# Second feed-forward: the expert output rows are gathered in two halves, and their mixes lie between the shared tiles

## The chip, the cores and the metric

The program runs on one core of one Trainium2 chip. The metric is the device time of one execution in microseconds (us). The program is one launch; host work is not counted. Engine names as in the profile: PE (TensorE), ACT (ScalarE), DVE (VectorE), POOL (GpSimd), SP (SyncE, which here only issues transfers).

## The reference, cut to what matters

Four layers are added one after the other to `x` of shape (8, 512, 128): attention with a relative bias, the feed-forward below, attention without bias, and the same feed-forward (same weights) again. Only the feed-forward matters for the change:

```python
logits = xf @ gate_w + gate_b                     # 4096 tokens, 8 experts
top_w, top_i = jax.lax.top_k(logits, 2)
gw = jax.nn.softmax(top_w, axis=-1)
combine = (gw[:, :, None] * one_hot(top_i, 8)).sum(axis=1)
for e in range(8):
    h = gelu(xf @ w1[e] + b1[e])
    out = out + combine[:, e:e + 1] * (h @ w2[e] + b2[e])
shared = gelu(xf @ ws1 + bs1) @ ws2 + bs2
return out + shared
```

Each token so goes to two different experts and to the shared one. The drawn inputs (seed 0) fix how many tokens each expert gets. First feed-forward: 807, 628, 2194, 784, 1446, 1404, 471, 458. Second: 685, 516, 1654, 640, 1648, 1866, 665, 518. Cut into tiles of 512 tokens that is 2, 2, 5, 2, 3, 3, 1, 1 tiles (19) in the first, and 2, 2, 4, 2, 4, 4, 2, 2 tiles (22) in the second, where experts 0 to 6 have 20.

## The kernel before

The four layers are four blocks of one program, named in the profile by a prefix: `a` (attention), `f` (first feed-forward), `m` (attention), `g` (second feed-forward). `f` and `g` are both made by `ffn`; `g` is the call with `early=False` and `out` given. Engines run their own instruction lists and meet only at semaphores.

**Routing.** `choose`, `place` and `hots` (DVE) with `ranks` and `order` (PE) give each of the 8192 (token, expert) pairs a slot; slots are grouped by expert in tiles of 512, and there are always 23 tiles (`ROUTED`). `index` holds, for each slot, the row of its token in `x_rows`; an empty slot gets the constant `MID` (2048). `slotu` holds, for each token, its two slots, the better expert's first, and `share` the two weights. `index_made` (L1614, L1616) writes `slotu` and `index`.

**Routed tiles.** For tile j, POOL gathers 512 token rows with four indirect DMAs (`gather_x`, L1236) into one of three buffers `xg`; so the gather of tile j waits until PE has turned tile j-3. PE turns the rows (`turn_gathered`), and computes the hidden layer (`hidden`, 12 matmuls) and the output (`output`, 12 matmuls) of the tile before it; every operand is split in a high and a low part, made by ACT (`rounded`, L1434) and DVE (`split`, L1584 the high part, L1586 the low part). `act_rounds` says which of the four hidden quarters ACT rounds: 0 and 2, DVE the others. PE turns the output back, DVE copies it (`bring_back`, L1599, tile `yrow`), and SP stores it to `y_rows` (`store_rows`, L1178). SP also loads each tile's weights (512 KB twice, L1165, L1169) and bias (L1174), by an expert number it reads from memory (L1160). Two semaphores, `y_stored0` and `y_stored1`, count the stores of even and odd tiles.

**Shared tiles.** The shared expert has eight tiles of 512 tokens, one for each batch entry b. In `f` they come before the routed tiles (`early`), and POOL makes their low parts (`low_of_shared`, L1257), some of them behind `gather_x`. In `g` they come after: tiles 0 to 22 are routed, 23 to 30 shared. `bring_back` adds a shared tile to the residual `resid` (L1594).

**The end of `g`.** After its 92 gathers of `x_rows`, POOL waits until all 23 tiles are stored, and then gathers for each block b of 512 tokens the rows of both experts, eight indirect DMAs (`gather_y`, L1251), into one of three buffers `yg`. `mix(b)` on DVE multiplies each with its `share` and adds it to `resid` (L1608, eight instructions for a block). Blocks 0 to 3 are mixed behind the tiles 27 to 30, blocks 4 to 7 after the last tile. SP stores a block when it is mixed (L1207).

In `f`, nothing is gathered from `y_rows`: layer `m` does it, with the `slotu` and `share` that `f` left.

```python
            def gather_y(b):
                if b == 0:
                    for par in range(2):
                        pool.wait_ge(s[f"y_stored{par}"], 16 * ((ROUTED + 1 - par) // 2))
```

The order on DVE ahead of the first routed tile is `shares()` and then `low_part(routed_at)`, the low part of that tile's input; PE's `hidden` waits for it. On POOL the order in `f` is `gather_x(0)`, `low_of_shared(6)`, `gather_x(1)`, `low_of_shared(7)`, then `gather_x(2)` and on.

## Time and profile before

| | us |
|---|---|
| median of 3 runs | 1541.83 (1538.89 to 1542.16) |
| the profiled execution | 1543.84 |
| its span (first to last instruction) | 1542.1 |
| PE busy | 1180.5 (77%) |
| DVE busy | 1029.4 (67%) |
| ACT busy | 832.2 (54%) |
| POOL busy | 686.7 (45%) |

`f` runs from about 493 to 751 us of the span, `g` from about 1238 to its end. No engine is busy throughout, so what a change is worth has to be read in its own stage: which engine, or which wait, sets the end there. Rows of the profile below read: start us, duration us, engine, line, operation, written tile <- read tiles; in square brackets the idle time of the engine before it and what ended it.

### The profile page before, as it was taken

The numbers are of one execution on the slowest core, as the hardware profiler recorded it, in microseconds if no ns is written. First come the engines' busy times: TensorE is split into PE (matmuls) and PEld (weight loads), VectorE is DVE, ScalarE is ACT, GpSimd is POOL, SyncE is SP. The second block draws the span as 40 slices with busy tenths as digits, with TensorE's granted clock in tenths as the row PEclk, the third lists the DMA queues.
The fourth block names the chain that finished last, engine by engine and source line by source line (L and its number), as shares of the span: only waits on it lengthen the run. The fifth ranks groups of instructions, "written<-read, shape, count | busy, mean of one in ns | idle before, by whom it ended". The sixth has DMA issues, their size and how long they took to land. (4 is left out here: it accounts for less than half of the span.)

```text
span 1542.1 us, 28070 instructions
## 1 busy us (share of the span) xinstructions
PE 1180.5 (77%) x9712; PEld 765.8 (50%) x9830; DVE 1029.4 (67%) x3397; ACT 832.2 (54%) x1644; POOL 686.7 (45%) x791
## 2 busy tenths in 40 slices
PE   1269999999984789997325789999998526999970
PEld 0124555555443567886212445555555325887850
DVE  5577887788722945765366878788884174776772
ACT  2116766666562766775111556776766325776740
POOL 4113554554213446771256544344421227773276
PEclk9969999999996898999756999999999757999985
DMA  4733344443202206998234133322220035888222
GB/s 99 118 58 87 93 125 125 112 131 110 53 30 80 78 22 163 257 219 185 70 83 98 41 69 79 75 65 62 63 58 24 21 137 124 249 247 208 76 78 73
DMA packets 107498, 159.88 MB, mean 104 GB/s; under 512 B 22358, under 2 KB 77206, under 8 KB 104086
## 3 DMA queue, kind: packets, MB, share of 16 engines
q1 hardware_dynamic: 96220, 136.81, 32.1%
q0 software_dynamic: 9984, 20.47, 7.5%
q8 instruction: 79, 1.29, 0.4%
q10 hardware_dynamic: 1152, 0.79, 0.3%
q14 instruction: 63, 0.52, 0.1%
HBM read 111.82 MB, written 46.19 MB: 102 GB/s over the span
## 5 line engine op out<-in xcount | busy, mean ns | idle before, releaser
L930 DVE CUSTOM_DVE_ANT_0 a_row_ps<-a_row_ps,a_rowbias 128x512 f32<-128x512 f32 (+3 forms) x512 | 234.7, 525 | 74.9 <-PE a_row_ps L680 44.5
L930 DVE CUSTOM_DVE_ANT_0 m_row_ps<-m_row_ps,m_rowmask 128x512 f32<-128x512 f32 (+3 forms) x512 | 233.9, 526 | 57.8 <-PE m_row_ps L680 31.0
L806 ACT ACTIVATE a_prob<-a_col_ps 128x512 f32<-128x512 f32 (+1 forms) x384 | 174.4, 528 | 84.7 <-PE a_col_ps L268 82.6
L806 ACT ACTIVATE m_prob<-m_col_ps 128x512 f32<-128x512 f32 (+1 forms) x384 | 174.3, 527 | 75.6 <-PE m_col_ps L313 74.1
L680 PE MATMUL m_row_ps<-m_ks,m_qs 128*128 128x384 bf16 (+3 forms) x496 | 112.0, 320 | 56.7 <-DVE m_rowmax L930 28.4
L680 PE MATMUL a_row_ps<-a_ks,a_qs 128*128 128x384 bf16 (+3 forms) x492 | 104.4, 320 | 56.8 <-DVE a_rowmax L930 28.8
L1586 DVE TENSOR_TENSOR f_hl<-f_hid,f_hh 128x512 fp32r<-128x512 f32 x124 | 92.3, 769 | 66.1 <-ACT f_hh L1434 64.5
L1236 POOL DMA_INDIRECT f_xg<-x_rows,f_index x92 | 100.6, 1094 | 62.1 <-PE f_turn_ps L1321 31.3
L1236 POOL DMA_INDIRECT g_xg<-x_rows,g_index x92 | 98.8, 1074 | 42.2 <-issue 23.5
L1586 DVE TENSOR_TENSOR g_hl<-g_hid,g_hh 128x512 fp32r<-128x512 f32 x124 | 83.9, 695 | 45.7 <-ACT g_hh L1434 43.5
L694 PE MATMUL m_col_ps<-m_qs,m_ks 128*128 128x384 bf16 (+3 forms) x481 | 95.1, 303 | 20.5 <-DMA m_qs<-maxima 9.1
L694 PE MATMUL a_col_ps<-a_qs,a_ks 128*128 128x384 bf16 (+3 forms) x461 | 87.9, 298 | 19.3 <-DMA a_qs<-maxima 9.7
L680 PEld LDWEIGHTS m_row_ps<-m_ks,m_qs 128*128 128x128 bf16 x512 | 43.9, 101 | 111.2 <-DVE m_rowmax L930 69.4
L680 PEld LDWEIGHTS a_row_ps<-a_ks,a_qs 128*128 128x128 bf16 x512 | 41.4, 99 | 109.5 <-DVE a_rowmax L930 54.0
L651 POOL DMA_INDIRECT m_yg<-y_rows,slotu x64 | 63.6, 993 | 64.5 <-POOLq L85 46.2
L1251 POOL DMA_INDIRECT g_yg<-y_rows,slotu x64 | 62.8, 981 | 65.3 <-DMA y_rows<-g_yrow 46.1
L712 PE MATMUL a_out_ps<-a_prob,a_vaug 128*32 128x512 f32 (+3 forms) x1024 | 78.8, 450 | 1.3 <-ACT a_prob L806 1.3
L712 PE MATMUL m_out_ps<-m_prob,m_vaug 128*32 128x512 f32 (+3 forms) x1024 | 77.2, 443 | 1.3 <-ACT m_prob L806 1.3
L694 PEld LDWEIGHTS m_col_ps<-m_qs,m_ks 128*128 128x128 bf16 x512 | 44.8, 100 | 66.2 <-ACT m_prob L806 31.8
L694 PEld LDWEIGHTS a_col_ps<-a_qs,a_ks 128*128 128x128 bf16 x512 | 45.4, 100 | 58.8 <-ACT a_prob L806 22.4
L930 DVE DVE_READ_ACCUMULATOR2_ANT m_rowmax<- 128x1 f32 x512 | 73.5, 143 | 0.0
L930 DVE DVE_READ_ACCUMULATOR2_ANT a_rowmax<- 128x1 f32 x512 | 73.3, 143 | 0.0
(380 smaller groups left out, 2931.8 us busy)
## 6 DMA issues: line engine op xcount, KB each, us to landing
f_w<-w_halves SPq DMA_DIRECT2D x46, 512.0 KB
g_w<-w_halves SPq DMA_DIRECT2D x46, 512.0 KB, 5.1
w_halves<-a_pair SPq DMA_DIRECT2D x18, 512.0 KB, 3.4
qk_parts<-a_qkp SPq DMA_DIRECT2D x48, 128.0 KB, 2.2
qk_parts<-m_qkp SPq DMA_DIRECT2D x48, 128.0 KB
y_rows<-f_yrow SPq DMA_DIRECT2D x23, 256.0 KB, 4.9
y_rows<-g_yrow SPq DMA_DIRECT2D x23, 256.0 KB, 5.6
a_pair<-in_whole SPq DMA_DIRECT2D x18, 256.0 KB, 2.7
```

The costliest lines, as they stand in the source:

```text
L651: nc.gpsimd.indirect_dma_start(out=yg[:, n % YG, r, k, :], out_offset=None, in_=yrows, in_offset=bass.IndirectOffsetOnAxis(ap=slotu[:, at: ...
L680: ins = nc.tensor.matmul(row_ps[i][:, col:col + width], qs[par][:, h, P * blk:P * (blk + 1)], ks[par][:, h, 0:width], start=True, stop=True)
L694: nc.tensor.matmul(col_ps[i][:, col:col + width], ks[par][:, h, P * blk:P * (blk + 1)], qs[par][:, h, P * blk:P * blk + width], start=(n = ...
L712: ins = nc.tensor.matmul(out_ps[32 * t:32 * (t + 1), q0:SEQ], vaug[par][:, j, h, :], prob[PBUF[h]][:, pcol:pcol + SEQ - q0], start=(j == 0 ...
L806: nc.scalar.activation(prob[PBUF[h]][:, SEQ * i:SEQ * i + width], col_ps[i][:, 0:width], ACT.Exp).then_inc(s["exp_done"], 1)
L930: ins = nc.vector.tensor_tensor_reduce(row_ps[i][:, col:col + width], row_ps[i][:, col:col + width], bias, 1.0, MASK, ALU.add, ALU.max, ro ...
L1236: nc.gpsimd.indirect_dma_start(out=xg[i % 3][:, k, :], out_offset=None, in_=gate.rows, in_offset=bass.IndirectOffsetOnAxis(ap=index[:, n:n ...
L1251: nc.gpsimd.indirect_dma_start(out=yg[b % 3][:, r, k, :], out_offset=None, in_=yrows, in_offset=bass.IndirectOffsetOnAxis(ap=slotu[:, n:n ...
L1586: nc.vector.tensor_tensor(hl[i % 2][:, k, :], hid[k][:], hh[i % 2][:, k, :].bitcast(F32), ALU.subtract).then_inc(s["h_split"], 1)
```

## The change

Five things in `ffn`, which so apply to `f` as well where they are not in a branch for `out`:

1. `xg` has eight buffers in place of three: the gather of tile j waits for the turn of tile j-8. The room for them, and for a `yg` that holds all eight blocks with both rows, comes from laying `yg` over the routing tiles (`room`).
2. `slotu` is sorted: the lower slot of a token first (`ordered`), and `share` is exchanged to match (`lower`, `upper`, `part`). Two more DVE instructions in `index_made`, seven more in `shares`. A token's two experts differ, so its lower slot never belongs to expert 7.
3. `tiles_stored` (only in `g`) works out how many even and odd tiles there are up to expert 6, and up to expert 7. POOL reads these numbers into a register and waits for so many stores: first for the 32 gathers of lower rows of all blocks, then for the 32 of upper rows.
4. A mix is now a half (b, r) of four instructions, in the order of `MIXES`: two to three halves behind each of the tiles 25 to 30, the last three after the last tile.
5. In shared tiles of `g`, ACT rounds quarters 0, 1 and 2, DVE only quarter 3.

```diff
--- before.py
+++ after.py
...
+XG = 8
...
-        lowhot = c.sb("lowhot", [P, 2 * NBLK, P], F16)
-        highhot = c.sb("highhot", [P, 2 * NBLK, SLOTB], F16)
-        highid = c.sb("highid", [P, 2 * NBLK, SLOTB], F16)
+
+        room = c.sb("room", [P, NBLK * (P + 2 * SLOTB)])
+        at_high, at_id = NBLK * P, NBLK * (P + SLOTB)
+        lowhot = room[:, 0:at_high].bitcast(F16).rearrange("p (n l) -> p n l", l=P)
+        highhot = room[:, at_high:at_id].bitcast(F16).rearrange("p (n h) -> p n h", h=SLOTB)
+        highid = room[:, at_id:].bitcast(F16).rearrange("p (n h) -> p n h", h=SLOTB)
...
 
-        xg = [c.sb(f"xg{i}", [P, KB, D]) for i in range(3)]
+        xg = [c.sb(f"xg{i}", [P, KB, D]) for i in range(XG)]
...
-        yg = [c.sb(f"yg{i}", [P, 2, KB, D]) for i in range(3)] if out is not None else None
+        yg = room[:, 0:2 * NBLK * D].rearrange("p (b r k d) -> p b r k d", b=NB, r=2, k=KB)
...
@@ -1133,12 +1141,20 @@
 
         def act_rounds(i):
 
-            return (0, 1, 2, 3) if early and is_shared(i) else (0, 2)
+            return ((0, 1, 2, 3) if early else (0, 1, 2)) if is_shared(i) else (0, 2)
 
...
+
+        MIXES = {2: [(0, 0), (1, 0)], 3: [(2, 0), (3, 0)], 4: [(4, 0), (5, 0)], 5: [(6, 0), (7, 0), (0, 1)],
+                 6: [(1, 1), (2, 1)], 7: [(3, 1), (4, 1)], 8: [(5, 1), (6, 1), (7, 1)]}
+        MIX_ORDER = [m for at in sorted(MIXES) for m in MIXES[at]]
+
+        def mixes_at(i):
+
+            return MIXES.get(i - ROUTED, [])
 
...
-                    sp.wait_ge(s["mixed"], 2 * b + 2)
+                    sp.wait_ge(s["mixed"], MIX_ORDER.index((b, 1)) + 1)
                     sp.dma_start(rows[:, blocks(b), :], resid[:, blocks(b), :]).then_inc(s["out_stored"], 16)
                 sp.wait_ge(s["out_stored"], 16 * NB)
 
@@ -1229,28 +1245,29 @@
             def gather_x(i):
                 if i == 0:
                     pool.wait_ge(s["index_ready"], 1)
-                if i >= 3:
-                    pool.wait_ge(s["xg_turned"], i - 2)
+                if i >= XG:
+                    pool.wait_ge(s["xg_turned"], i - XG + 1)
                 for k in range(KB):
                     n = KB * i + k
                     nc.gpsimd.indirect_dma_start(
-                        out=xg[i % 3][:, k, :], out_offset=None, in_=gate.rows,
-                        in_offset=bass.IndirectOffsetOnAxis(ap=index[:, n:n + 1], axis=0)).then_inc(s[f"xg{i % 3}_full"], 16)
-
-            def gather_y(b):
+                        out=xg[i % XG][:, k, :], out_offset=None, in_=gate.rows,
+                        in_offset=bass.IndirectOffsetOnAxis(ap=index[:, n:n + 1], axis=0)).then_inc(s[f"xg{i % XG}_full"], 16)
+
+            def gather_y(b, r):
                 if b == 0:
+
                     for par in range(2):
-                        pool.wait_ge(s[f"y_stored{par}"], 16 * ((ROUTED + 1 - par) // 2))
-                    pool.wait_ge(s["slots_ready"], 1)
-                if b >= 3:
-                    pool.wait_ge(s["mixed"], 2 * (b - 2))
-                    pool.wait_ge(s[f"yg{b % 3}_full"], 16 * 2 * KB * (b // 3))
-                for r in range(2):
-                    for k in range(KB):
-                        n = r * NBLK + KB * b + k
-                        nc.gpsimd.indirect_dma_start(
-                            out=yg[b % 3][:, r, k, :], out_offset=None, in_=yrows,
-                            in_offset=bass.IndirectOffsetOnAxis(ap=slotu[:, n:n + 1], axis=0)).then_inc(s[f"yg{b % 3}_full"], 16)
+                        least = SEQ * NB // SEQ // 2 if r == 0 else SEQ * NB // SEQ
+                        tiles = pool.value_load(storedi[0:1, r, par:par + 1], min_val=16 * least,
+                                                max_val=16 * ((ROUTED + 1) // 2))
+                        pool.wait_ge(s[f"y_stored{par}"], tiles)
+                        pool.sem_inc(s["rows_awaited"], 1)
+                for k in range(KB):
+                    n = r * NBLK + KB * b + k
+                    nc.gpsimd.indirect_dma_start(
+                        out=yg[:, b, r, k, :], out_offset=None, in_=yrows,
+                        in_offset=bass.IndirectOffsetOnAxis(ap=slotu[:, n:n + 1], axis=0)).then_inc(
+                        s[f"{('low', 'high')[r]}_rows_full{b}"], 16)
 
...
             for j in range(2 if early else 0, ROUTED):
                 gather_x(j)
             if out is not None:
-                for b in range(NB):
-                    gather_y(b)
+                pool.wait_ge(s["slots_ready"], 1)
+                for r in range(2):
+                    for b in range(NB):
+                        gather_y(b, r)
 
...
 
+            def tiles_stored():
+
+                link(nc.vector.tensor_scalar(stored[:, :, 0], end_of[:, E - 2:E], 1.0, None, ALU.add))
+                link(nc.vector.tensor_copy(stored[:, :, 1], end_of[:, E - 2:E]))
+                link(nc.vector.tensor_copy(storedi[:], stored[:]))
+                link(nc.vector.tensor_scalar(storedi[:], storedi[:], 1, None, ALU.logical_shift_right))
+                link(nc.vector.tensor_scalar(storedi[:], storedi[:], 4, None, ALU.logical_shift_left))
+
             def shares():
+
                 dve.wait_ge(s["ratio_ready"], 2)
                 link(nc.vector.tensor_scalar(wsum[:], ratio[:], 1.0, None, ALU.add))
-                link(nc.vector.reciprocal(share[:, 0], wsum[:]))
-                link(nc.vector.tensor_tensor(share[:, 1], ratio[:], share[:, 0], ALU.mult))
+                link(nc.vector.reciprocal(first_share[:, 0], wsum[:]))
+                link(nc.vector.tensor_tensor(first_share[:, 1], ratio[:], first_share[:, 0], ALU.mult))
+                both = slot[:].rearrange("p (r n) -> p r n", r=2)
+                nc.vector.tensor_tensor(lower[:], both[:, 0], both[:, 1], ALU.is_lt)
+                link(nc.vector.tensor_tensor(upper[:], both[:, 0], both[:, 1], ALU.is_ge))
+                for r, mine in enumerate((lower, upper)):
+                    nc.vector.tensor_tensor(part[:, r, 0], first_share[:, 0], mine[:], ALU.mult)
+                    ins = nc.vector.tensor_tensor(part[:, r, 1], first_share[:, 1], (upper, lower)[r][:], ALU.mult)
+                link(ins)
+                link(nc.vector.tensor_tensor(share[:], part[:, :, 0], part[:, :, 1], ALU.add))
 
...
 
-            def mix(b):
-
-                dve.wait_ge(s["shared_added"], b + 1)
-                dve.wait_ge(s[f"yg{b % 3}_full"], 16 * 2 * KB * uses_of(b, 3))
-                for r in range(2):
-                    for k in range(KB):
-                        n = KB * b + k
-                        ins = nc.vector.scalar_tensor_tensor(resid[:, n, :], yg[b % 3][:, r, k, :], share[:, r, n:n + 1],
-                                                             resid[:, n, :], ALU.mult, ALU.add)
-                    ins.then_inc(s["mixed"], 1)
-                    dve.wait_ge(s["mixed"], 2 * b + r + 1)
+            mixes = [0]
+
+            def mix(b, r, added):
+
+                if added:
+                    dve.wait_ge(s["shared_added"], b + 1)
+                dve.wait_ge(s[f"{('low', 'high')[r]}_rows_full{b}"], 16 * KB)
+                for k in range(KB):
+                    n = KB * b + k
+                    ins = nc.vector.scalar_tensor_tensor(resid[:, n, :], yg[:, b, r, k, :], share[:, r, n:n + 1],
+                                                         resid[:, n, :], ALU.mult, ALU.add)
+                ins.then_inc(s["mixed"], 1)
+                mixes[0] += 1
+                dve.wait_ge(s["mixed"], mixes[0])
 
             def index_made():
-                nc.vector.tensor_copy(slotu[:], slot[:]).then_inc(s["slots_ready"], 1)
+                both = slot[:].rearrange("p (r n) -> p r n", r=2)
+                nc.vector.tensor_tensor(ordered[:, 0], both[:, 0], both[:, 1], ALU.min)
+                link(nc.vector.tensor_tensor(ordered[:, 1], both[:, 0], both[:, 1], ALU.max))
+                nc.vector.tensor_copy(slotu[:].rearrange("p (r n) -> p r n", r=2), ordered[:]).then_inc(s["slots_ready"], 1)
                 dve.wait_ge(s["order_full"], 1)
                 nc.vector.tensor_scalar(index[:], order_ps, float(MID), None, ALU.add).then_inc(s["index_ready"], 1)
 
@@ -1639,9 +1681,10 @@
                     tile(i)
                 bring_back(NB - 2)
                 bring_back(NB - 1)
+            if out is not None:
+                tiles_stored()
             shares()
             low_part(routed_at)
-            MIXES = {ROUTED + 4 + b: b for b in range(4)} if out is not None else {}
             for i in range(routed_at, TILES):
                 tile_low = i + 1 if i > routed_at else None
                 if tile_low is not None and tile_low < TILES:
@@ -1649,13 +1692,14 @@
                 tile(i)
                 if i == routed_at:
                     low_part(i + 1)
-                if i in MIXES:
-                    mix(MIXES[i])
+                if out is not None:
+                    for b, r in mixes_at(i):
+                        mix(b, r, i >= ROUTED + b + 2)
             bring_back(TILES - 2)
             bring_back(TILES - 1)
             if out is not None:
-                for b in range(len(MIXES), NB):
-                    mix(b)
+                for b, r in mixes_at(TILES):
+                    mix(b, r, True)
```

Where instructions move. On POOL, at the end of `g`, first the kernel before (`g_yg` are the gathered expert rows):

```order
L1263 TENSOR_TENSOR g_highid<-g_highhot,g_token 128x1472 x2
L1236 DMA g_xg<-x_rows,g_index 128x128 x92
L1251 DMA g_yg<-y_rows,slotu 128x128 x64
L1062 UNCONDITIONAL_BRANCH
```

and the changed one (`g_room` holds the gathered rows, `g_storedi` the counts of stores):

```order
L1280 TENSOR_TENSOR g_room<-g_room,g_token 128x1472 x2
L1252 DMA g_xg<-x_rows,g_index 128x128 x92
L1261 TENSOR_LOAD g_storedi
L1261 ISA x2
L1261 TENSOR_LOAD g_storedi
L1261 ISA x2
L1267 DMA g_room<-y_rows,slotu 128x128 x32
L1261 TENSOR_LOAD g_storedi
L1261 ISA x2
L1261 TENSOR_LOAD g_storedi
L1261 ISA x2
L1267 DMA g_room<-y_rows,slotu 128x128 x32
```

The 64 gathers stay, cut in two by two register loads each.

On DVE, the last shared tile (30) and the end of `g`, before:

```order
L1594 TENSOR_TENSOR resid<-g_back_ps,resid 128x512
L1608 SCALAR_TENSOR_TENSOR resid<-g_yg,share,resid 128x128 x8
L1586 TENSOR_TENSOR g_hl<-g_hid,g_hh 128x512
L1584 CAST g_hh<-g_hid 128x512
L1586 TENSOR_TENSOR g_hl<-g_hid,g_hh 128x512 x2
L1584 CAST g_hh<-g_hid 128x512
L1586 TENSOR_TENSOR g_hl<-g_hid,g_hh 128x512
L1594 TENSOR_TENSOR resid<-g_back_ps,resid 128x512
L1608 SCALAR_TENSOR_TENSOR resid<-g_yg,share,resid 128x128 x8
L1594 TENSOR_TENSOR resid<-g_back_ps,resid 128x512 x2
L1608 SCALAR_TENSOR_TENSOR resid<-g_yg,share,resid 128x128 x32
```

and the same place in the changed kernel:

```order
L1630 TENSOR_TENSOR resid<-g_back_ps,resid 128x512
L1646 SCALAR_TENSOR_TENSOR resid<-g_room,share,resid 128x128 x8
L1622 TENSOR_TENSOR g_hl<-g_hid,g_hh 128x512 x3
L1620 CAST g_hh<-g_hid 128x512
L1622 TENSOR_TENSOR g_hl<-g_hid,g_hh 128x512
L1630 TENSOR_TENSOR resid<-g_back_ps,resid 128x512
L1646 SCALAR_TENSOR_TENSOR resid<-g_room,share,resid 128x128 x8
L1630 TENSOR_TENSOR resid<-g_back_ps,resid 128x512 x2
L1646 SCALAR_TENSOR_TENSOR resid<-g_room,share,resid 128x128 x12
```

After the last tile 12 mix instructions are left where there were 32, and each shared tile has one CAST on DVE in place of two.

On DVE ahead of the first routed tile, the changed kernel in `g` (in `f` the same; before, the low part `g_xl` followed on the first of these rows):

```order
L1596 TENSOR_TENSOR g_first_share<-g_ratio,g_first_share 128x32
L1598 TENSOR_TENSOR g_lower<-g_slot 128x32
L1599 TENSOR_TENSOR g_upper<-g_slot 128x32
L1601 TENSOR_TENSOR g_part<-g_first_share,g_lower 128x32
L1602 TENSOR_TENSOR g_part<-g_first_share,g_upper 128x32
L1601 TENSOR_TENSOR g_part<-g_first_share,g_upper 128x32
L1602 TENSOR_TENSOR g_part<-g_first_share,g_lower 128x32
L1604 TENSOR_TENSOR share<-g_part 128x64
L1611 TENSOR_TENSOR g_xl<-g_turn_ps,g_xh 128x512
```

Seven new instructions stand ahead of the first routed tile's low part. In `g` the five of `tiles_stored` come ahead of them too. Two more, of `ordered`, stand ahead of `index` in both.

## Rows read from the trace of the kernel before

**Rows 1.** The page: the span.
```profile
span 1542.1 us, 28070 instructions
```

**Rows 2.** The chain of waits, end of `g`: start us, us, what.
```profile
1450.84 2.28 DMA y_rows<-g_yrow
...
1453.37 0.94 POOL g_yg L1251
...
1488.23 0.94 POOL g_yg L1251
...
1534.42 2.49 DMA g_yg<-y_rows,slotu
```

**Rows 3.** The gathers of expert rows: duration min/median/max in ns, first and last start.
```profile
L1251 POOL DMA_INDIRECT g_yg<-y_rows,slotu x64: 938/944/1421, 1453.4 to 1534.4; - x64
```

**Rows 4.** Timeline of SP, `g`: stores of tile 0, tile 15, and tiles 19 to 22.
```profile
1306.66 0.39 SPq L1178 DMA_DIRECT2D y_rows<-g_yrow  x1
...
1402.67 0.39 SPq L1178 DMA_DIRECT2D y_rows<-g_yrow  x1
...
1432.78 18.41 SPq L1178 DMA_DIRECT2D y_rows<-g_yrow  x4
```

**Rows 5.** Timeline of DVE, end of `g`: mixes of blocks 1 and 7.
```profile
1487.12 2.31 DVE L1608 SCALAR_TENSOR_TENSOR resid<-g_yg,share,resid 128x128 f32<-128x128 f32 x8 [3.35 <-DMA g_yg<-y_rows,slotu]
...
1537.03 2.31 DVE L1608 SCALAR_TENSOR_TENSOR resid<-g_yg,share,resid 128x128 f32<-128x128 f32 x8 [7.72 <-DMA g_yg<-y_rows,slotu]
```

**Rows 6.** Register loads by SP: duration min/median/max in ns.
```profile
L1160 SPq TENSOR_LOAD <-g_experti x23: 263/266/686, 1250.0 to 1422.4; - x23
```

**Rows 7.** Timeline of DVE and PE, first feed-forward, ahead of the first routed tile.
```profile
577.05 0.19 DVE L1568 TENSOR_TENSOR share<-f_ratio,share 128x32 f32<-128x32 f32 x1
577.27 0.69 DVE L1575 TENSOR_TENSOR f_xl<-f_turn_ps,f_xh 128x512 fp32r<-128x512 f32 x1
...
578.07 0.58 PE L1345 MATMUL f_hid_ps<-f_xh,f_w 128*128 128x512 f32 x1 [1.82 <-issue]
```

**Rows 8.** Timeline of DVE, POOL, PE, first feed-forward: index and shared tile 6.
```profile
548.46 0.19 DVE L1614 CAST slotu<-f_slot 128x64 uint32<-128x64 f32 x1
548.56 0.25 DVE L1616 TENSOR_SCALAR f_index<-f_route_ps 128x92 uint32<-128x92 f32 x1
...
554.25 1.27 POOL L1257 TENSOR_TENSOR f_xl<-f_xnT,f_xh 128x512 fp32r<-128x512 f32 x1
...
555.62 0.77 PE L1345 MATMUL f_hid_ps<-f_xh,f_shared_w 128*128 128x512 f32 x1 [4.33 <-issue]
```

**Rows 9.** Timeline of DVE, `g`: index, and the first routed tile's low part.
```profile
1272.62 0.25 DVE L1616 TENSOR_SCALAR g_index<-g_route_ps 128x92 uint32<-128x92 f32 x1 [2.44 <-PE g_route_ps L1311]
...
1281.47 0.69 DVE L1575 TENSOR_TENSOR g_xl<-g_turn_ps,g_xh 128x512 fp32r<-128x512 f32 x1 [7.89 <-ACT g_xh L1428]
```

**Rows 10.** Timeline of POOL, `g`: first, gated, stretched and last-but-three of the token gathers.
```profile
1273.17 1.12 POOL L1236 DMA_INDIRECT g_xg<-x_rows,g_index  x1 [6.84 <-DVE g_index L1616]
...
1319.25 0.94 POOL L1236 DMA_INDIRECT g_xg<-x_rows,g_index  x1 [0.85 <-PE g_turn_ps L1321]
...
1321.74 1.39 POOL L1236 DMA_INDIRECT g_xg<-x_rows,g_index  x1 [0.30 <-issue]
...
1402.62 0.94 POOL L1236 DMA_INDIRECT g_xg<-x_rows,g_index  x1 [0.86 <-PE g_turn_ps L1321]
```

**Rows 11.** Busy time by stretch, `g`: PE, PEld, DVE, ACT, POOL, granted clock, DMA share, GB/s.
```profile
1306.00:1318.00 12.00, 12.00 (x59) 9.85 (x58) 8.72 (x17) 8.74 (x16) 9.16 (x10) 1.00 0.81 228
...
1455.00:1460.00 5.00, 5.00 (x25) 4.04 (x25) 3.69 (x7) 4.28 (x8) 3.81 (x4) 1.00 0.21 56
1490.00:1495.00 5.00, 4.65 (x11) 3.65 (x12) 3.69 (x7) 0.00 (x0) 3.78 (x5) 0.50 0.42 107
```

**Rows 12.** Timeline of ACT, first feed-forward: outputs of tiles 14 and 19, and a bias wait.
```profile
684.53 0.69 ACT L1462 ACTIVATE f_outT<-f_out_ps,f_bias 128x512 f32<-128x512 f32 x1 [1.28 <-PE f_out_ps L1359]
...
700.26 1.26 ACT L1452 ACTIVATE f_hid<-f_hid_ps,f_bias 128x512 f32<-128x512 f32 x2 [6.70 <-DMA f_bias<-in_bias]
...
728.15 0.69 ACT L1462 ACTIVATE f_outT<-f_out_ps,f_bias 128x512 f32<-128x512 f32 x1 [1.28 <-PE f_out_ps L1359]
```

More of the change, by code:

```diff
@@ L1316, in turn_gathered @@
             def turn_gathered(j):
-                pe.wait_ge(s[f"xg{j % 3}_full"], 16 * KB * uses_of(j, 3))
+                pe.wait_ge(s[f"xg{j % XG}_full"], 16 * KB * uses_of(j, XG))
                 if j > 0:
```

12 lines of the change are left out of this document (8 added, 4 removed).

## The prediction

> **What bounds the kernel now.** I read the page first, for the span [rows 1], then the chain of waits from its end backwards, since only its last stage can tell what the second feed-forward costs. The chain ends in POOL: after the last expert tile is stored (2.28 us to land, and 0.25 us more) 64 gathers follow each other from 1453.37 to 1534.42, and each gather row is fed by the one before it [rows 2]. That is 81.05 us for 63 steps, 1.287 each; a gather itself takes 0.94 us [rows 3], and 0.30 us lie between two. The timeline of DVE shows the other side: it waits for gathers before each mix, 3.35 us already at block 1 and 7.72 us at block 7 [rows 5]. So from 1453 on the end is set by when POOL may start and by 64 times its pace. PE's shared tiles lie under it.
>
> The timeline of SP gives the start. Stores of tile 0 and 15 are 96.01 us apart, 6.40 a tile. From tile 15 to 19 it is 30.11 us, 4.5 more than four tiles, and from 19 to 22 it is 18.06, 6.02 each [rows 2, 4]. Before, POOL waits for tile 22.
>
> **The change part by part.**
>
> *Start of the gathers.* Experts 0 to 6 fill 20 tiles (token counts), so the lower rows need tile 19. Its store is issued at 1432.78 [rows 4]; with the same 2.28 and 0.25 us the gathers start at 1435.31 in place of 1453.37: **-18.06**. POOL has long finished with token rows by then: the last four gathers start at 1402.62 before [rows 10] and go earlier now.
>
> *Their pace.* All 64 remain. The upper half follows at about 1477, when tile 21 (issued near 1445) is in. I take 81.05 us again: **0**. The least is 63 steps of 1.25, 2.3 us less; the excess comes from gathers stretched from 0.94 to 1.39 [rows 10], some six of them. If twelve were stretched it would be 2.4 us more. A mix does not stretch them: a gather beside eight mix instructions takes 0.94 [rows 2, 5]. The Trainium skill (SBUF — State Buffer, section Who interferes with whom) says that a DVE instruction with two SBUF inputs, as a mix has, and a GpSimd instruction that reads SBUF hold each other up. By it the 60 mix instructions that now lie beside gathers, in place of 56, would add an estimated 4 x 0.29 = 1.2 us to the sum. The row does not show it.
>
> *Register loads.* Four, each with two checks. The first two pass while POOL is idle and waits for stores. The other two stand between the halves. SP's load takes 0.266 us, at most 0.686 [rows 6]; two are 0.5 to 1.4, and with their checks I take **+0.8**, near the median. The Trainium skill (DMA: Bandwidth & Descriptors, section Latency and other measured facts) puts a tensor_load at no less than about 600 ns; by it the term would be an estimated 1.5 with the checks, 0.7 more in the sum. The row stands at less than half of 600 ns, and decides.
>
> *The last mix.* After the last gather, DVE had eight instructions, 2.31 us [rows 5]; now four, with the other half long done: **-1.15**.
>
> *Mixes between shared tiles, and the CAST moved to ACT.* In 5 us of shared tiles DVE is busy 3.69 and ACT 4.28, PE 5.00 [rows 11]; per tile of 6.02 that is 4.4 on DVE. Less one CAST and with two half mixes of 1.16 it is about 6.3, so each tile may slip 0.3 us. From tile 28 on DVE waits for rows instead: the last upper gather of block b is number 36 + 4b, so it starts at 1435.31 + 0.8 + (35 + 4b) x 1.287, and its rows are there 2.6 us later [rows 2, 5]: 1484 for block 0, 1494 for block 2, 1504 for block 4. Tile 30 is split in between, its rows are brought back near 1508, and the last mix begins near 1520. Cover of about 9 us: **0**. ACT's 0.5 us for one more quarter also fits in its idle 0.7 of 5 us.
>
> *First feed-forward, shares.* Seven more DVE instructions stand ahead of the first routed low part. There the low part starts 0.22 us after the start of the product before it, and PE waits for it, 1.82 us [rows 7]: no cover. Chained steps cost 0.22, unchained 0.10 [rows 7, 8]: 0.10 + 0.22 + 3 x 0.10 + 0.22 + 0.22 = **+1.1**.
>
> *First feed-forward, index.* Two more instructions, 0.10 + 0.22, ahead of the index. POOL's low part of shared tile 6 stands behind the first gather, and PE has waited 4.33 us for it [rows 8]: **+0.3**. In the second feed-forward the same lies in DVE's wait of 2.44 us, and twelve more chained steps (2.6 us) in its wait of 7.89 us [rows 9]: 0.
>
> *Eight buffers for token rows.* In the second feed-forward the gathers run at 1.25 us each from 1273.17 [rows 10], 5.0 a tile against PE's 6.4, so they no longer stop at 1319 and end near 1390. In the first, tiles 3 to 7 are gathered under the shared tiles, and then the gate is again one tile per turn. POOL gains nothing that anyone waits for. The price is traffic beside the weights, and for it there is a row: from 1306 to 1318 the gathers already ran at their full pace, and PE was busy 12.00 of 12.00 us [rows 11]. So **0**. What does change place is the slow stretch of the empty slots: they all gather the same token row. In the first feed-forward tiles 19 to 22 are empty; ACT waits up to 6.70 us for a bias then, and five tiles take 43.62 us in place of 32.0, 11.6 lost [rows 12]. In the second, tiles 21 and 22 are (nearly) empty and 4.5 are lost [rows 4]. Now the same gathers come five tiles (or 18 us) earlier, beside the same weight loads; I leave both losses. Bounds: one or both fade (-4.5, at most -16), or each empty tile costs half as much again (+2 to +8).
>
> *Sum:* -18.06 + 0.8 - 1.15 + 1.1 + 0.3 = -17.0. The profiled execution took 1543.84 (1.7 around its span [rows 1]): 1526.8. The median of the runs is 2.0 lower, 1541.83; against it the sum gives **1524.8 us**.
>
> **The rivals.**
>
> *Slower: the free-running gathers delay the weights.* With the gate opened, the gathers' share of the DMA engines grows by a quarter beside 1 MB of weights per tile, and the DMA share is 0.81 at that pace [rows 11]. If the bias or weight came late, every tile would be late, as in the stretch where five tiles lost 11.6 us, 2.3 each [rows 12]. Some 13 tiles in the second feed-forward and 7 in the first run beside gathers that were gated before: 20 x 2.3 = 46, so 1571. It decides from 0.85 us per tile, where the 17.0 are gone. Against it: PE without a gap at full pace. 5%.
>
> *The shared tiles end last.* Three waits of DVE (tiles 28 to 30) leave PE idle, and after such a wait the granted clock was 0.50 [rows 11], 1.2 of 2.4 GHz. A shared tile of 6.02 would take 12. Three of them add 18 to a chain that ends at 1508 with 9 to spare: 1534 for all three; PE idles only on part of each, so about 1530. 7%.
>
> *The lower half does not start early.* If the counted tiles were all used ones, or the rows of expert 7 were among the lower, POOL would wait for tile 21 or 22: start 12 or 18 us later, 1537 or 1543 (no change). The code and the counts speak against it. 5%.
>
> *The slow stretch fades*, since token rows come before the busiest time: 4 to 12 us less, 1521 to 1513. For it: a deeper ring lets late rows wait unseen. Against: the rows that waited are for weights and biases, not token rows. 13%.
>
> **How the numbers follow.** Forecast 70%, slow stretch fades 13%, shared tiles last 7%, weights delayed 5%, no early start 5%. A measurement here tells 0.2%, 3 us, from nothing. Faster takes the first three and half of the smaller misses: 0.93; within 0.2%: 0.03; slower: 0.04. The forecast's own bounds are about -4 (pace, run-to-run) and +5 (loads, pace, empty tiles). The range takes in part of the third and most of the second case: 1517 to 1532.
>
> **What would show it.** Right: the first gather of expert rows near 1437 (1435.3 plus the 1.4 of the first feed-forward), the last near 1519; the first mixes without a wait, those of upper rows with waits of 2 to 5 us, on DVE; about 12 mix instructions after the last tile; the chain of waits still ending in POOL's gathers. In the first feed-forward a longer PE wait ahead of the first routed tile, 2.9 in place of 1.82. Wrong: PE or DVE at the end of the chain; gaps of PE at 1320 to 1390; token gathers that end later than 1400; a span of the first feed-forward changed by more than 3 us.

## The result, and the profile after

The changed kernel takes 1526.39 us (median of 6 runs, 1522.56 to 1531.91); the kernel before took 1540.49 in its six. The ratio is 0.9909, 95% interval 0.9885 to 0.9933: **14.1 us faster**, at least 10.3 and at most 17.7. The forecast was 1524.8.

The profiled execution after is the shortest of its six, 1522.56. It lies 21.3 below the profiled one of before, so the two traces have to be compared stage by stage. The columns are the span, the first layer up to the last store of token rows (`x_rows<-a_gx`), from there to the first weight of layer `m`, the same without what the slow stretch costs, from `m` to the first token gather of `g`, from there to the first gather of expert rows, the 63 steps of those gathers, the last mix, and what follows it:

```
         span   a      f       f, less lost  m..g    to gather  pace   mix   tail
before  1542.1  484.5  266.32  254.77        522.36  180.20     81.05  4.92  2.76
after   1520.8  479.6  264.61  255.83        523.62  163.41     80.80  3.69  5.02
```

16.8 of the 21.3 us lie where they were forecast, ahead of the gathers of expert rows. 4.9 lie in layer `a`, where nothing was changed (its end lies between 479.7 and 487.4 us in the twelve profiles of this study). In the tail 2.3 us were lost that the forecast does not have. Spans are printed to 0.1 us, so a tail is good to 0.05.

The chain of waits of the kernel after, at the end of `g` (start us, us, what):

```profile
1427.26 3.26 DMA y_rows<-g_yrow
...
1431.29 1.05 POOL g_room L1267
...
1512.09 2.43 DMA g_room<-y_rows,slotu
1514.64 1.14 DVE resid L1646 x4
```

It is the chain of [rows 2] with another start: the store at its head is tile 19's, not tile 22's. The same end in the timelines of SP and POOL:

```profile
1427.26 0.38 SPq L1194 DMA_DIRECT2D y_rows<-g_yrow  x1
...
1431.29 1.05 POOL L1267 DMA_INDIRECT g_room<-y_rows,slotu  x1 [45.08 <-DMA y_rows<-g_yrow]
...
1472.00 0.94 POOL L1267 DMA_INDIRECT g_room<-y_rows,slotu  x1 [0.30 <-issue]
1473.25 0.94 POOL L1267 DMA_INDIRECT g_room<-y_rows,slotu  x1 [0.30 <-issue]
```

From the store's issue to the first gather it is 4.03 us (3.26 to land, 0.77 more), against 2.53 in [rows 2]. The upper half begins at 1473.25, one ordinary step of 1.25 after the lower half's last (the 32nd gather, 1472.00): the register loads between them show no gap at all. POOL's loads (duration min/median/max in ns, first and last start):

```profile
L1261 POOLq TENSOR_LOAD <-g_storedi x4: 283/293/516, 1370.9 to 1458.5; - x4
```

The two loads of the upper half took 0.28 us each, and the later of them began at 1458.5, some 15 us before the gather that they stand ahead of: POOL's queue of instructions runs that far ahead of its gathers. The timeline of DVE, mixes of `g`:

```profile
1451.82 2.32 DVE L1646 SCALAR_TENSOR_TENSOR resid<-g_room,share,resid 128x128 f32<-128x128 f32 x8
...
1471.21 1.13 DVE L1646 SCALAR_TENSOR_TENSOR resid<-g_room,share,resid 128x128 f32<-128x128 f32 x4
1474.57 1.14 DVE L1646 SCALAR_TENSOR_TENSOR resid<-g_room,share,resid 128x128 f32<-128x128 f32 x4 [2.23 <-DMA g_room<-y_rows,slotu]
...
1504.59 1.14 DVE L1646 SCALAR_TENSOR_TENSOR resid<-g_room,share,resid 128x128 f32<-128x128 f32 x4 [0.66 <-DMA g_room<-y_rows,slotu]
1509.73 1.14 DVE L1646 SCALAR_TENSOR_TENSOR resid<-g_room,share,resid 128x128 f32<-128x128 f32 x4 [4.00 <-DMA g_room<-y_rows,slotu]
1514.64 1.14 DVE L1646 SCALAR_TENSOR_TENSOR resid<-g_room,share,resid 128x128 f32<-128x128 f32 x4 [3.77 <-DMA g_room<-y_rows,slotu]
```

Of the eight halves with lower rows, seven find their rows there when DVE comes, and the eighth (1474.57) waits 2.2 us. Seven of the eight upper halves wait, 0.7 to 4.0 us each. Busy time by stretch, `g` (columns as in [rows 11]):

```profile
1320.00:1390.00 70.00, 70.00 (x349) 58.13 (x348) 51.60 (x89) 52.14 (x89) 50.37 (x53) 1.00 0.93 244
...
1490.00:1495.00 5.00, 3.40 (x9) 2.73 (x10) 4.49 (x9) 0.00 (x0) 3.78 (x5) 0.66 0.39 109
```

With the gate opened PE still has no gap from 1320 to 1390, at a DMA share of 0.93. The shared tiles near the end run with gaps and at a mean granted clock of 0.66, and end in time all the same. SP's waits (in total, times, longest):

```profile
SPq L1063 <- PEq L1063: 2.7, 2, 2.5
```

Before, the same line read "0.3, 2, 0.2". The name in this row is not the cause. PE's queue, which it names, was done at 1503.2. The last instructions of the engines all start at 1520.8, so they wait for one another there, and what counts is which engine's list ended last. Each list closes with an instruction DRAIN (line 1063 after, 1062 before; duration min/median/max in ns, first and last start). After the change:

```profile
L1063 POOLq DRAIN  x1: 22662/22662/22662, 1498.0 to 1498.0; - x1
L1063 PEldq DRAIN  x1: 1117/1117/1117, 1502.1 to 1502.1; - x1
L1063 SPq DRAIN  x1: 7/7/7, 1518.3 to 1518.3; - x1
```

and before:

```profile
L1062 POOLq DRAIN  x1: 20897/20897/20897, 1520.4 to 1520.4; - x1
L1062 SPq DRAIN  x1: 7/7/7, 1541.9 to 1541.9; - x1
```

POOL's DRAIN ended at 1520.6, 8.5 us after the start of the last gather; before at 1541.3, 6.9 after it. SP's list ends when the last block of the output has landed: at 1541.9 before, 0.6 us behind POOL, but at 1518.3 after, 2.3 us ahead of POOL. So after the change POOL's DRAIN sets the tail.

In the first feed-forward the slow stretch has moved. The timeline of ACT, outputs of tiles 11 to 14 and one of four waits for a bias:

```profile
661.52 0.69 ACT L1481 ACTIVATE f_outT<-f_out_ps,f_bias 128x512 f32<-128x512 f32 x1 [0.55 <-PE f_out_ps L1378]
...
672.00 1.27 ACT L1471 ACTIVATE f_hid<-f_hid_ps,f_bias 128x512 f32<-128x512 f32 x2 [8.96 <-DMA f_bias<-in_bias]
675.32 0.71 ACT L1481 ACTIVATE f_outT<-f_out_ps,f_bias 128x512 f32<-128x512 f32 x1
684.55 0.71 ACT L1481 ACTIVATE f_outT<-f_out_ps,f_bias 128x512 f32<-128x512 f32 x1
689.55 0.69 ACT L1481 ACTIVATE f_outT<-f_out_ps,f_bias 128x512 f32<-128x512 f32 x1 [0.47 <-PE f_out_ps L1378]
```

Three tiles take 28.0 us in place of 19.2: 8.8 lost, against 11.6 in [rows 12], where it began at tile 14. Counted from the last store of token rows it begins at 181.9 us, before at 200.0.

### The profile page after: what moved, and what is told of

It is laid out like the page before. It is cut to its first block and busy times, and to the rows that moved or that the text cites. A ratio compares the mean times of both kernels' runs of the same rounds, so it can differ in the third digit from the quotient of the medians.

```text
span 1520.8 us, 28101 instructions
## 1 busy us (share of the span) xinstructions
PE 1173.3 (77%) x9712; PEld 763.0 (50%) x9830; DVE 1029.5 (68%) x3412; ACT 835.2 (55%) x1652; POOL 669.0 (44%) x791
## 5 line engine op out<-in xcount | busy, mean ns | idle before, releaser
L695 PE MATMUL m_col_ps<-m_qs,m_ks 128*128 128x384 bf16 (+3 forms) x481 | 94.4, 300 | 22.5 <-DMA m_qs<-maxima 9.5
L1252 POOL DMA_INDIRECT f_xg<-x_rows,f_index x92 | 90.6, 985 | 38.7 <-issue 26.8
L1252 POOL DMA_INDIRECT g_xg<-x_rows,g_index x92 | 90.6, 985 | 34.6 <-issue 27.4
L1267 POOL DMA_INDIRECT g_room<-y_rows,slotu x64 | 62.5, 977 | 64.3 <-DMA y_rows<-g_yrow 45.1
L713 PE MATMUL a_out_ps<-a_prob,a_vaug 128*32 128x512 f32 (+3 forms) x1024 | 75.5, 435 | 1.3 <-ACT a_prob L807 1.3
L1471 ACT ACTIVATE f_hid<-f_hid_ps,f_bias 128x512 f32<-128x512 f32 x92 | 59.8, 692 | 22.7 <-DMA f_bias<-in_bias 14.9
```

Source lines behind the costliest of these rows:

```text
L695: nc.tensor.matmul(col_ps[i][:, col:col + width], ks[par][:, h, P * blk:P * (blk + 1)], qs[par][:, h, P * blk:P * blk + width], start=(n = ...
L713: ins = nc.tensor.matmul(out_ps[32 * t:32 * (t + 1), q0:SEQ], vaug[par][:, j, h, :], prob[PBUF[h]][:, pcol:pcol + SEQ - q0], start=(j == 0 ...
L1252: nc.gpsimd.indirect_dma_start(out=xg[i % XG][:, k, :], out_offset=None, in_=gate.rows, in_offset=bass.IndirectOffsetOnAxis(ap=index[:, n: ...
L1267: nc.gpsimd.indirect_dma_start(out=yg[:, b, r, k, :], out_offset=None, in_=yrows, in_offset=bass.IndirectOffsetOnAxis(ap=slotu[:, n:n + 1] ...
L1471: nc.scalar.activation(hid[k][:], hid_ps[k][:], ACT.Gelu, bias=bias_of(i)[:, k:k + 1]).then_inc(s["gelu_done"], 1)
```

## The experiments

Each kernel was timed in five rounds beside the kernel before. Medians differ by some 4 us between batches (the kernel before had 1539.3, 1543.9 and 1542.4 in the three), so the ratios are what is compared. "Lost" is what the outputs of routed tiles take beyond 6.41 us a tile, in the profiled run.

```
                   us      ratio  95% interval    lost f   g  to gather  tail
three buffers     1524.6  0.9886  0.9862-0.9909   12.95 6.68   168.29    3.37
wait for all      1543.8  1.0019  1.0003-1.0035   14.89 3.27   180.35    5.06
before + eight    1542.2  1.0015  1.0000-1.0031   11.46 4.26   181.22    3.83
mixes last        1528.3  0.9922  0.9898-0.9946   10.86 3.83   163.82    5.02
constant counts   1528.9  0.9918  0.9893-0.9944   14.33 4.07   164.90    4.84
shares later      1528.3  0.9905  0.9880-0.9929   13.39 4.50   164.26    4.81
rows spread       1514.6  0.9829  0.9802-0.9856    0.02 0.13   159.91    5.02
spread + later    1510.9  0.9789  0.9763-0.9815    0.00 0.00   161.78    4.93
before + spread   1522.8  0.9877  0.9854-0.9899    0.00 0.00   175.61    2.74
spread + three    1511.7  0.9798  0.9770-0.9825    0.00 0.00   159.72    3.30
```

**Three buffers for token rows**, the rest of the change kept.

```diff
-XG = 8
+XG = 3
```

> The changed kernel with three buffers for the token rows in place of eight; all else as changed. Theory (the gain is the earlier start of the expert-row gathers): 14 us below the kernel before, as the changed kernel, within 2 us; first expert-row gather about 160 us after the first token gather of g, since the last token gather starts near 130 us after it, long before. Rival (the eight buffers let the slow stretch of the empty tiles fade, 3 us of it in f): 3 to 5 us slower than the changed kernel, about 1530. The loss in the slow stretch of f (steps between outputs of neighbouring tiles above 6.41 us) is then 11.6 as in the kernel before, against 8.8 in the profile of the changed one.

0.9886, so the eight buffers bring nothing; the interval overlaps that of the change. The losses of the slow stretch are there with three too, 12.95 us in `f` where 11.6 was expected. The first gather of expert rows comes 168.29 us after the first token gather, not 160: 6.7 us are lost in the slow stretch of `g`, and tile 19's store takes 6.1 us from its issue to the first gather.

**Wait for all tiles**: both halves wait for the last store, as before the change, the split, mixes and buffers kept.

```diff
-                        tiles = pool.value_load(storedi[0:1, r, par:par + 1], min_val=16 * least,
-                                                max_val=16 * ((ROUTED + 1) // 2))
-                        pool.wait_ge(s[f"y_stored{par}"], tiles)
-                        pool.sem_inc(s["rows_awaited"], 1)
+                        pool.wait_ge(s[f"y_stored{par}"], 16 * ((ROUTED + 1 - par) // 2))
```

> The changed kernel, but POOL waits for the stores of all 23 tiles ahead of the first half (constants, no register). Theory: the first expert-row gather comes 18 us later, and the end with it: about 1543 to 1545, 17 us above the changed kernel, 2 to 3 above the kernel before (the steps in f stay, the last mix is still shorter). Rival (the gain comes from mixes in halves between the tiles or from ACT's third quarter): it stays at about 1527.

1.0019: the whole gain is gone. The timeline of POOL, its first gather of expert rows:

```profile
1455.88 1.05 POOL L1263 DMA_INDIRECT g_room<-y_rows,slotu  x1 [60.44 <-DMA y_rows<-g_yrow]
```

That is 180.35 us after the first token gather, where before it was 180.20. The gain comes from the earlier start, and the rest of the change on its own is worth nothing or a little less (0.5 to 5.4 us slower by the interval).

**Eight buffers in the kernel before**, with `room` laid over the one-hot matrices as in the change.

```diff
-        xg = [c.sb(f"xg{i}", [P, KB, D]) for i in range(3)]
+        xg = [c.sb(f"xg{i}", [P, KB, D]) for i in range(XG)]
...
-                if i >= 3:
-                    pool.wait_ge(s["xg_turned"], i - 2)
+                if i >= XG:
+                    pool.wait_ge(s["xg_turned"], i - XG + 1)
```

> The kernel before with eight buffers for the token rows and nothing else. Theory: 0, 1540, within 2 us; PE without gaps between tiles where the gathers run free. Rival that the slow stretch fades: 3 to 5 us faster, 1536. Rival that free-running gathers delay the weights: slower by 3 us or more, 1544 and up.

1.0015, 0 to 4.8 us slower: no gain from this side either. 1.1 us of it is the tail: POOL's DRAIN ends 8.5 us after the start of the last gather here too.

**Mixes last**: none between the shared tiles.

```diff
-        MIXES = {2: [(0, 0), (1, 0)], 3: [(2, 0), (3, 0)], 4: [(4, 0), (5, 0)], 5: [(6, 0), (7, 0), (0, 1)],
-                 6: [(1, 1), (2, 1)], 7: [(3, 1), (4, 1)], 8: [(5, 1), (6, 1), (7, 1)]}
+        MIXES = {8: [(b, r) for r in range(2) for b in range(NB)]}
```

> The changed kernel with all 16 half mixes behind the last tile, lower halves first. Theory (the end is set by POOL's gathers, mixes lie under them): the same as the changed kernel, within 1 us, 1526; DVE is done with the shared tiles near 1490 of the span, eight lower halves take 9.3 us, then it waits for each upper half. Rival (without mixes between tiles DVE becomes the end): about 9 us slower, 1535.

0.9922 against 0.9909. POOL's pace sets the end and DVE catches up under it, wherever the mixes stand.

**Constant counts** in place of those that POOL loads.

```diff
-                        tiles = pool.value_load(storedi[0:1, r, par:par + 1], min_val=16 * least,
-                                                max_val=16 * ((ROUTED + 1) // 2))
-                        pool.wait_ge(s[f"y_stored{par}"], tiles)
-                        pool.sem_inc(s["rows_awaited"], 1)
+                        pool.wait_ge(s[f"y_stored{par}"], 16 * (10, 11)[r])
```

> The changed kernel, but POOL waits for 20 and 22 stored tiles by constants (right for the drawn tokens) and reads no register. Theory: the two loads between the halves cost nothing, as the trace of the changed kernel has no gap there; ahead of the first gather the 0.77 us from landing to first gather go back to 0.25: 0 to -1 us against the changed kernel, 1525 to 1526. Rival (register waits cost 3 us, the part of the forecast that is missing): 1523.

0.9918: the loads cost nothing that can be measured, as the step of 1.25 us to 1473.25 says too. One part of the expectation failed: with constants it is still 0.77 us from the landing of tile 19's store to the first gather (4.48 to land, 5.25 in all). So these 0.5 us above the 0.25 of [rows 2] are not the register loads; what they are stays open.

**Shares later**: in `f` the low part of the first routed tile is made ahead of the shares, and the index ahead of the ordered slots.

```diff
-            shares()
             low_part(routed_at)
+            shares()
```

> The changed kernel with the sorting of slots behind the index, and the shares behind the first routed low part, in both feed-forwards. Theory: PE's waits in f go back from 4.99 and 2.93 us to 4.33 and below 1.82: -1.4 to -2 us, 1524.5. Rival (these steps are not on the path): 0.

0.9905, no difference that these runs can tell. The traces can, a little. From the last shared output to the first routed one it is 22.00 us after the change, 22.11 with rows spread and 22.16 with three buffers besides; it is 21.05 and 20.99 in the two kernels with shares later. PE's two waits went back from 4.99 and 2.93 us to 4.33 and 1.50, as the theory had them; of these 2.1 us about 1 reaches the first routed output, under the scatter of a median.

**Rows spread.** A wholly empty tile gathers rows 0 to 511 in place of 512 times row 2048, the row of token 2048 (one of the expectations below calls it a row of zeros, which it is not). Empty slots of tiles that are partly filled keep that one row. This changes which tokens the empty tiles compute, and nobody reads their output.

```diff
+                nc.vector.tensor_scalar(empty[:], expert[:], float(E), None, ALU.is_equal)
+                link(nc.vector.tensor_tensor(spread[:], token[:, 0:KB].unsqueeze(1).broadcast_to([P, ROUTED, KB]),
+                                             empty[:].unsqueeze(2).broadcast_to([P, ROUTED, KB]), ALU.mult))
...
-                nc.vector.tensor_scalar(index[:], order_ps, float(MID), None, ALU.add).then_inc(s["index_ready"], 1)
+                nc.vector.scalar_tensor_tensor(index[:], order_ps, float(MID), spread[:].rearrange("p t k -> p (t k)"),
+                                               ALU.add, ALU.add).then_inc(s["index_ready"], 1)
```

> The changed kernel, but the slots of wholly empty tiles get different token rows (0 to 511) in place of one row for all; two more DVE instructions early in the routing. Theory that the slow stretch comes from many reads of one row: the 8.8 us lost in f go, and part of the 4.5 in g: -9 to -12 us, 1516. Rival (the stretch comes from gathers beside weight loads as such): 0, 1526.5.

0.9829, some 12 us below the change. No output of a routed tile is late by more than 0.04 us in `f` and 0.34 us in `g`. The DMA view, 655 to 680 us, of the kernel after (queues: packets, MB, share of 16 engines; then issues, with KB each and median us to landing):

```profile
q0 software_dynamic: 398, 0.79, 60.5%
q1 hardware_dynamic: 2471, 3.00, 37.0%
...
f_w<-w_halves SPq DMA_DIRECT2D x5, 512.0 KB, 12.4
```

and of the kernel with rows spread:

```profile
q1 hardware_dynamic: 3799, 5.18, 68.1%
q0 software_dynamic: 481, 0.98, 17.7%
...
f_w<-w_halves SPq DMA_DIRECT2D x8, 512.0 KB, 4.3
```

q0 carries POOL's gathers. 16 engines for 25 us are 400 us: 398 packets took 242 of them, 0.61 us each, where 481 spread ones took 71, 0.15 each. A packet (2 KB on average, so some four rows) that reads the row that all others read takes four times as long, and holds its DMA engine from the weights, which landed after 12.4 us in place of 4.3. PE's side, same stretch (columns as in [rows 11]), after and with rows spread:

```profile
655.00:680.00 25.00, 18.59 (x85) 14.60 (x83) 11.15 (x19) 10.52 (x18) 8.05 (x9) 0.93 0.98 152
```

```profile
655.00:680.00 25.00, 25.00 (x127) 20.87 (x126) 18.10 (x31) 19.18 (x32) 14.59 (x14) 1.00 0.86 247
```

A DMA share of 0.98 with 152 GB/s beside 0.86 with 247: the fuller queue moved less. Many reads of the one row do not cost time everywhere. By the token counts, tiles 3, 7, 9 and 13 of `g` have 384 to 508 of their 512 slots on it, and the outputs of tiles 1 to 15 still follow each other by 6.41 to 6.45 us in every profile; tile 21 has 506, and with rows spread one output of that stretch is 0.34 us late, and 1.75 in the kernel with three buffers besides, and the next ones make up for it. The large losses came with wholly empty tiles, four on end in `f` and one behind tile 21 in `g`.

**Spread and later**: both edits above in one kernel.

> The edits of the two kernels before it together: sorting and shares later, rows of empty tiles spread. Theory: the sum of both, -11 to -14 against the changed kernel, 1513 to 1515. Rival: what the first saves is lost again in a wait elsewhere, 1516.

0.9789, 32.6 us below the kernel before, the largest gain of the study. It is more than expected: 18.5 us below the change by the ratios, where the sum of both parts was 11 to 14. The excess is not explained, and the interval overlaps that of rows spread alone.

**Before with rows spread**, nothing of the change.

> The kernel before, with one thing more: a wholly empty tile gathers 512 different rows (0 to 511) in place of 512 times the row of zeros. Theory (the slow stretch is caused by many reads of one row, and has nothing to do with this change): the outputs of f step by 6.4 us throughout (11.55 us lost in the profiled run before, now under 1), g likewise (4.44, now under 1), and the time falls by 11 to 16 us against the kernel before, as far as spread rows took the changed kernel (1528 to 1514.6 us), while the gathers of expert rows still begin some 180 us after the first token gather's (the 4.4 us of g less: about 176). Rival (the two act together: the stretch costs what it does only in interplay with the order of the change): under 6 us, or over 20.

0.9877: 19.0 us (15.6 to 22.5), more than the 11 to 16 expected. The trace has the 16.0 of the slow stretches. 2.45 more lie between the last shared and the first routed output of `f` (18.81 in place of 21.26). The rows there are of the granted clock, 583 to 588 and 588 to 593 us, before:

```profile
583.00:588.00 5.00, 1.67 (x7) 1.53 (x7) 3.09 (x6) 1.77 (x4) 3.74 (x4) 0.71 0.52 143
588.00:593.00 5.00, 5.00 (x15) 3.88 (x15) 2.34 (x4) 3.35 (x7) 3.78 (x5) 0.61 0.19 52
```

and with rows spread:

```profile
583.00:588.00 5.00, 3.16 (x16) 2.72 (x17) 2.35 (x4) 2.33 (x5) 3.78 (x5) 1.00 0.48 151
588.00:593.00 5.00, 5.00 (x26) 4.07 (x25) 4.06 (x7) 3.67 (x8) 3.78 (x5) 1.00 0.56 167
```

After the waits for the first routed tile PE came back to its full clock in the one execution and not yet in the other. Nothing of the edit stands there, and the kernel before with eight buffers, which does not have the edit, shows 18.72 us at the same place. So I take the 2.45 for scatter; each kernel has one profiled run, and how its others stood is not known. The slow stretch is separate from the change, and its price is 12 to 19 us, not known better: by the ratios 12.3, 13.6, 17.9 and 19.0 us in the four pairs of kernels that differ by it alone.

**Spread rows with three buffers.**

> The changed kernel with spread rows and three buffers for gathered tokens in place of eight. Theory (eight buffers bring nothing, with the slow stretch or without it): 1512 to 1517 us, the ratio against the kernel before within 0.002 of that of spread rows with eight buffers (0.9829). Rival (without the slow stretch the gathers that run ahead are a gain, since a tile's weights and tokens no longer wait for each other): slower by 3 us or more than with eight, with waits of TensorE for gathered tokens between the first tiles of f and g. Second rival (gathers that run ahead take bandwidth from the weights): faster by 3 us or more.

0.9798 against 0.9829 with eight: 4.8 us lower in the ratios, with intervals that overlap. The theory had the two within 0.002, so it missed, and the second rival had the size (3 us or more faster). It is the third pair in which three buffers were no slower than eight (the others differ by 2.3 and 3.4 us, the same way). 1.1 to 1.7 of it is seen: the tail is 2.76 with three and 3.83 with eight in the form before, 3.37 and 5.02 in the changed form, 3.30 and 5.02 with rows spread. POOL's DRAIN in the changed kernel with three buffers:

```profile
L1063 POOLq DRAIN  x1: 20939/20939/20939, 1505.4 to 1505.4; - x1
```

It ends 6.9 us after the start of the last gather (1519.48), where with eight it was 8.5. That holds without exception: 6.9 in the four kernels with three buffers for token rows, 8.5 in the eight with eight. Each of these buffers has a semaphore of its own; but the changed form also has sixteen semaphores for expert rows in place of three, and with three token buffers its DRAIN ends after the same 6.9 us as before the change. What in the five more buffers makes it longer was not tried. Bandwidth taken from weights, as the second rival has it, is not seen in the outputs of the routed tiles. What the rest of the 2.3 to 4.8 us is, if it is more than scatter, stays open, and spread, later and three buffers were not tried together.

## Why the prediction was right, and where it was off

**What bounds the end.** Right. The chain ends in POOL's gathers as in [rows 2], and taking the earlier start away took the whole gain away (1.0019).

**Start, -18.06.** Right in kind and 1.3 too large: 180.20 to 163.41 is -16.8, of which 0.3 is a slow stretch that was shorter. I took over 2.28 + 0.25 us from the store of tile 22 [rows 2]. Tile 19's took 3.26 + 0.77. The DMA share of the two stretches differs, of after and of before (columns as in [rows 11]):

```profile
1427.00:1431.00 4.00, 4.00 (x19) 3.23 (x18) 2.73 (x6) 3.81 (x7) 0.00 (x0) 1.00 0.63 201
```

```profile
1450.00:1454.00 4.00, 4.00 (x19) 3.23 (x18) 2.72 (x6) 4.00 (x8) 0.63 (x1) 1.00 0.21 66
```

Tile 19's store lands among other transfers, 0.63 in place of 0.21. The miss repeats: from the store's issue to the first gather it is 4.0 to 6.1 us in the eight kernels that start from tile 19, and 2.4 to 3.0 in the four that start from tile 22. Of the 1.5 us here 1.0 is the landing and 0.5 the way from there to the gather, which constants in place of loads did not shorten. That the traffic makes the landing longer is the likely reading, and was not tested. The start within the span was 1431.29, not 1437, chiefly because layer `a` was 4.9 us shorter in this execution.

**Pace, 0.** 80.80 against 81.05, right. The estimate of 1.2 us by the Trainium skill (SBUF — State Buffer, section Who interferes with whom) is not seen: 60 mix instructions beside the gathers, and the pace was 0.25 shorter. The pace alone could not tell it, as it lies between 79.05 and 81.91 us in the twelve profiles; but a mix instruction took 0.35 us beside a gather and alone.

**Register loads, +0.8.** Too large: 0 in the trace, and nothing measurable with constants. The size of one load was about right (0.28 us each in mid-stream); the step that failed is that two loads between the halves stand in the way of the gathers. POOL's queue had done them some 15 us before the upper half's first gather. The Trainium skill (DMA: Bandwidth & Descriptors, section Latency and other measured facts) gives a floor of about 600 ns for a tensor_load, which would by estimate be 1.2 us for the two. POOL's four loads took 0.28 to 0.52 us each, and the measurement decides.

**Last mix, -1.15; mixes and CAST, 0.** From the last gather to the end of the last mix it is 1.23 less, and the mixes are 0 within the scatter (0.9922 with all mixes last). But the last mix was not paid out in full. The working took for granted that the end of the kernel follows the last mix. POOL's DRAIN does not, and it now ends last. From the last gather's start to the end of the span it is 7.7 us before, 7.1 with three buffers (0.6 less) and 8.7 with eight (1.0 more, where 1.15 less was forecast).

**Shares, +1.1, and index, +0.3.** The timelines of DVE and PE, `f` after the change, to be held against [rows 7]:

```profile
573.19 0.18 DVE L1602 TENSOR_TENSOR f_part<-f_first_share,f_upper 128x32 f32<-128x32 f32 x1
...
573.61 0.22 DVE L1604 TENSOR_TENSOR share<-f_part 128x64 f32<-128x64 f32 x1
573.87 0.69 DVE L1611 TENSOR_TENSOR f_xl<-f_turn_ps,f_xh 128x512 fp32r<-128x512 f32 x1
...
574.66 0.77 PE L1364 MATMUL f_hid_ps<-f_xh,f_w 128*128 128x512 f32 x1 [2.93 <-issue]
```

PE's wait grew from 1.82 to 2.93 us, the 1.1 of the working. The wait of shared tile 6 [rows 8] grew from 4.33 to 4.99, 0.7 in place of 0.3: one gather ahead of POOL's low part was stretched to 1.41. That one is no scatter: the seven profiles of the changed form with this order all have it, the two with the index first do not (0.94). The whole of `f` without its slow stretch is 1.1 longer.

**Eight buffers, 0.** Right for the bandwidth: no gap of PE from 1320 to 1390. But the working only asked what the gathers take from others. It did not look at what a kernel does when it ends, and there stands the term that it lacks: the **tail, +2.3**. Eight buffers in place of three make 1.6 to 1.7 of it, as POOL's DRAIN ends 8.5 us after the last gather's start in place of 6.9; the other 0.6 is the part of the shorter last mix that POOL's DRAIN took back.

**The slow stretch, left as it was.** It moved by three tiles, 18.1 us, where the working said five tiles or 18 us, and was 8.8 us in this execution. In six kernels that share it the profiled runs lost 10.9 to 14.9, so the 11.6 of one run stood for a size that varies by 4. That it is caused by the empty tiles' one row was said; that it could fade was given 13% and did not happen by itself. The argument against it was sound: the rows that wait are weights and biases, held up by slow packets of the gathers.

**The sum.** By the traces -16.8 - 0.25 - 1.2 + 1.1 + 2.3 = -14.9; the medians say -14.1, the forecast -17.0. Start, loads, shares and tail miss by +1.3, -0.8, -0.3 and +2.3; with the small ones they make +2.1, inside the range. Misses of both signs stand in it, so a part of the nearness is luck. The sum leaves out what the traces show in stages without a term: -4.9 in layer `a`, -2.8 in the slow stretch of `f`, +1.3 from `m` to the first token gather of `g`; I take these for scatter between executions.

**The rivals.** Weights delayed by free gathers: not seen, as PE has no gap from 1320 to 1390, and with three buffers the time is the same within the interval. Shared tiles last: the clock did fall, to 0.66, but their last rows were brought back at 1503.24 and the chain ended at 1515.78, in gathers. No early start: made on purpose it costs 1543.8, where the rival said 1543 (the kernel before took 1539.3 beside it).

## What to carry to other kernels

Where a serial engine ends the program, ask which of its inputs exist early, and split the work there; the gain is the distance of the two releases, less what the earlier one takes longer to land in traffic. Padding that gathers one fixed row is not free: let each slot of an empty tile name a row of its own. And count the tail: work taken off the last store gains only as far as no other engine ends later, and a deeper ring that nobody waits for can still lengthen that engine's end.

## What the runs showed that was not expected

- One row read by every packet: 0.61 us a packet in place of 0.15, weights to landing 12.4 us in place of 4.3, 11.6 + 4.4 us of the kernel before, and 12 to 19 us in the timed runs when spread.
- The end of the program grew with the buffers: 1.1 to 1.7 us for five, in three pairs. POOL's DRAIN ended 8.5 us after the start of the last gather in place of 6.9; the row of SP's waits named PE's queue, which had long been done.
- POOL's queue read its registers some 15 us ahead of the gathers behind them, so loads in mid-stream cost nothing.
- The clock after like waits of PE came back sooner or later from one profile to the next, with 2.45 us between the kernel before and two variants of it at one place of `f`. No kernel was profiled twice, so this is not separated from the variants.
